# Turning softmax probabilities: one VectorE transpose and sixteen SBUF to SBUF transfers per block in place of sixteen VectorE transposes

### What does this kernel compute?

```python
def xattn(x, ctx, mask, bias, ln_weight, wq, wk, wv, wout):   # fp32
    xn = rmsnorm(layernorm(x)) * ln_weight
    q, k, v = heads(xn @ wq.T), heads(ctx @ wk.T), heads(ctx @ wv.T)   # [8, 128, 32, 128]
    p = softmax(where(mask, q @ k^T + bias, -inf)); p = where(mask, p, 0)
    return layernorm(x) + (p @ v) @ wout.T
x = x + xattn(...)
y = layernorm(x)
out = x + y @ W.T + b + sum_e softmax(q_e . k_e / sqrt(32)) * (y @ A_e.T) @ Bm_e.T    # 8 experts, rank 16
```

### Which lines change?

`turn_probs` on VectorE becomes a single transpose of the 128x512 tile: each 32x32 square is turned in place on its own 32 partitions, and written to a new tile, `blocks_t`. SyncE then issues 16 transfers a block, each of 32 partitions with 512 bytes, that take the squares to their partitions in `probs_t`. Four semaphores, one for each group of 32 destination partitions, count them; TensorE waits for all four and reads `probs_t` in pieces of 32 columns. VectorE waits for the transfers of the block before, since they read `blocks_t`. The last four blocks are turned by TensorE as before. SyncE's, VectorE's and TensorE's loops over groups are unrolled (the other engines keep theirs), and a scratch size of the build is set to 8192.

```diff
+        blocks_t = sb("blocks_t", [P, HALF * P], F32)
...
+        blocks_turned = sem("blocks_turned")
+        moved = [sem(f"moved{k}") for k in range(P // SQUARE)]
...
             # SyncE
+            def turn_squares(s, j):
+                if isinstance(s, int) and s >= BLOCKS - NB:
+                    return
+                sp.wait_ge(blocks_turned, s + 1)
+                if s > 0:
+                    sp.wait_ge(pv_done, s)
+                for k in range(P // SQUARE):
+                    for q in range(P // SQUARE):
+                        sp.dma_start(probs_t[SQUARE * k:SQUARE * (k + 1), P * q:P * (q + 1)],
+                                     blocks_t[SQUARE * q:SQUARE * (q + 1), P * k:P * (k + 1)]).then_inc(moved[k], 16)
             def step(g, p):
+                s0 = NB * g
                 if exists(g + 2):
                     sp.wait_ge(w_lo_done[QK1], g + 2)
                     load(QK1, g + 2)
+                turn_squares(s0, 0)
                 if exists(g + 3):
                     sp.wait_ge(w_lo_done[WV], g + 3)
                     load(WV, g + 3)
...
+                turn_squares(s0 + 1, 1)
...
                 if exists(g + 1):
                     sp.wait_ge(w_lo_done[WO], g + 1)
                     load(WO, g + 1)
+                turn_squares(s0 + 2, 2)
...
                 if exists(g + 3):
                     sp.wait_ge(w_lo_done[QK0], g + 3)
                     load(QK0, g + 3)
+                turn_squares(s0 + 3, 3)
...
-            per_group(sp, step)
+            for g in range(G):
+                step(g, g % 2)
...
             # VectorE, turn_probs
                 dve.wait_ge(probs_ready, s + 1)
                 if not isinstance(s, int) or s > 0:
-                    dve.wait_ge(pv_done, s)
-                to = probs_t[:, :].rearrange("p (b q) -> p b q", b=HALF)
-                for q in range(0, P, SQUARE):
-                    for k in range(0, P, SQUARE):
-                        t = nc.vector.transpose(to[k:k + SQUARE, :, q:q + SQUARE], pr[q:q + SQUARE, :, k:k + SQUARE])
-                t.then_inc(probs_turned, 1)
+                    for k in range(P // SQUARE):
+                        dve.wait_ge(moved[k], 64 * s)
+                nc.vector.transpose(blocks_t[:, :].rearrange("p (k b q) -> p k b q", k=P // SQUARE, b=HALF),
+                                    pr.rearrange("p b (k c) -> p k b c", c=SQUARE)).then_inc(blocks_turned, 1)
...
             # TensorE, probs_v
-                if isinstance(s, int) and s > BLOCKS - NB:
+                from_blocks = not isinstance(s, int) or s <= BLOCKS - NB
+                turned = probs_t[:, :].rearrange("p (c b q) -> p c b q", c=P // SQUARE, b=HALF)
+                if not from_blocks:
                     pe.wait_ge(pt_copied, s - (BLOCKS - NB))
                 else:
-                    pe.wait_ge(probs_turned, s)
+                    for k in range(P // SQUARE):
+                        pe.wait_ge(moved[k], 64 * s)
...
-                                  probs_t[:, P * i:P * (i + 1)], start=True, stop=True)
+                                  turned[:, :, i, :] if from_blocks else probs_t[:, P * i:P * (i + 1)],
+                                  start=True, stop=True)
...
-    nc = bacc.Bacc("TRN2", target_bir_lowering=False, num_devices=1)
+    nc = bacc.Bacc("TRN2", target_bir_lowering=False, num_devices=1, dynamic_dma_scratch_size=8192)
```

More of the change, by code:

```diff
@@ L194, in build @@
         probs_ready = sem("probs_ready")
-        probs_turned = sem("probs_turned")
+        blocks_turned = sem("blocks_turned")
+        moved = [sem(f"moved{k}") for k in range(P // SQUARE)]
         pt_done = sem("pt_done")
@@ L286, in step @@
                     sp.dma_start(fq_raw, f_wq).then_inc(fq_in, 16)
+                turn_squares(s0 + 1, 1)
+                if isinstance(g, int) and g == G - 2:
                     sp.wait_ge(w_lo_done[QK0], G)
@@ L735, in step @@
                         dve.wait_ge(resid_done, B)
-            per_group(dve, step)
+            for g in range(G):
+                step(g, g % 2)
             def normalise(b):
@@ L989, in step @@
                         output_pair(s - 3, j, p, g + 1)
-            per_group(pe, step)
+            for g in range(G):
+                step(g, g % 2)
             turn_probs(BLOCKS, 0)
```

### Where does the old version spend its time?

How to read it: one execution, slowest core, us unless ns; L and a number is a source line. 1 busy time by engine, 2 the same in 40 slices (tenths; PEclk the granted TensorE clock), 3 DMA queues, 4 the chain that set the end, 5 groups by cost and what they waited for, 6 DMA issues and landing times.

```text
span 911.0 us, 14655 instructions
## 1 busy us (share of the span) xinstructions
PE 896.1 (98%) x5264; PEld 792.9 (87%) x5264; DVE 720.9 (79%) x1826; ACT 345.4 (38%) x905; POOL 106.1 (12%) x97
## 2 busy tenths in 40 slices
PE   6989999999999999999999999999999999999998
PEld 5879888888888888888888888888888888888997
DVE  5899877877787778877787778777887778797764
ACT  4444433333343434343333334343434333434222
POOL 1251110111001110111011100111011101110221
PEclk9999999999999999999999999999999999999999
DMA  8212111110111011110111011101111111010001
GB/s 294 93 49 74 38 38 47 53 47 23 52 46 52 25 50 46 52 35 34 52 46 52 23 52 46 52 24 45 52 46 39 36 53 47 26 53 5 12 35 47
DMA packets 20238, 45.36 MB, mean 50 GB/s; under 512 B 2288, under 2 KB 4464, under 8 KB 19952
## 3 DMA queue, kind: packets, MB, share of 16 engines
q1 hardware_dynamic: 20208, 44.97, 15.1%
HBM read 42.86 MB, written 2.10 MB: 49 GB/s over the span
## 4 chain that ended last, share of the span: by engine, by line
PE 90%; DVE 6%; issue 2%; DMA 1%; POOL 0%; ACT 0%; SPq 0%; POOLq 0%
PE ps_v L828 6%; PE ps_v L827 6%; PE ps_v L826 6%; PE ps_o L826 6%; PE ps_pv L941 6%; PE ps_q L827 6%; PE ps_q L826 6%; PE ps_k L827 6%; PE ps_k L826 6%; PE ps_q L828 6%; PE ps_k L828 6%; PE ps_o L827 6%; PE ps_o L828 6%; PE ps_s L895 6%; DVE probs_t L691 1%
## 5 line engine op out<-in xcount | busy, mean ns | idle before, releaser
L691 DVE STREAM_TRANSPOSE probs_t<-probs 32x128 f32<-32x128 f32 x960 | 290.2, 302 | 12.3
L512 ACT ACTIVATE probs<-probs,neg_max 128x128 f32<-128x128 f32 x256 | 99.8, 391 | 220.0 <-DVE neg_max L706 220.0
L342 POOL TENSOR_TENSOR bias_mask<-bias_sb,mask_neg 128x512 f32<-128x512 f32 x64 | 75.8, 1186 | 692.1 <-DVE probs L703 692.1
L826 PE MATMUL ps_v<-wv_hi,c_hi 128*128 128x256 f32 x512 | 145.6, 284 | 1.5 <-DVE wv_lo L573 1.5
L703 DVE TENSOR_TENSOR probs<-ps_s,bias_mask 128x512 f32<-128x512 f32 x64 | 44.3, 692 | 129.4 <-PE ps_s L895 129.2
L828 PE MATMUL ps_v<-wv_hi,c_lo 128*128 128x256 f32 x512 | 145.6, 284 | 0.0
L827 PE MATMUL ps_v<-wv_lo,c_hi 128*128 128x256 f32 x512 | 145.5, 284 | 0.0
L826 PE MATMUL ps_q<-x_hi,wqk_hi 128*128 128x512 f32 x252 | 103.4, 410 | 0.4 <-DVE wqk_lo L573 0.4
L826 PE MATMUL ps_k<-c_hi,wqk_hi 128*128 128x512 f32 x252 | 103.2, 410 | 0.0
L826 PEld LDWEIGHTS ps_v<-wv_hi,c_hi 128*128 128x128 f32 x512 | 98.8, 193 | 4.2 <-DVE wv_lo L573 1.9
L827 PEld LDWEIGHTS ps_v<-wv_lo,c_hi 128*128 128x128 f32 x512 | 98.8, 193 | 2.3
(11 more groups left out here) (158 smaller groups left out, 1521.1 us busy)
## 6 DMA issues: line engine op xcount, KB each, us to landing
raw<-wk SPq DMA_DIRECT2D x32, 256.0 KB, 2.9
raw<-wv SPq DMA_DIRECT2D x16, 512.0 KB, 3.3
raw<-wq SPq DMA_DIRECT2D x32, 256.0 KB, 2.6
raw<-wo SPq DMA_DIRECT2D x16, 512.0 KB, 3.4
resid<-x SPq DMA_DIRECT2D x2, 1024.0 KB, 10.6
bias_sb<-bias SPq DMA_DIRECT2D x16, 128.0 KB, 3.2
out<-resid SPq DMA_DIRECT2D x8, 256.0 KB, 2.0
v_sb<-ctx_t SPq DMA_DIRECT2D x4, 256.0 KB, 3.9
```

Source lines behind the costliest of these rows:

```text
L342: nc.gpsimd.tensor_tensor(bias_mask[:, j % 2], one, mask_neg[:, HALF * half:HALF * (half + 1), :], ALU.add).then_inc(bm_ready, 1)
L512: e = nc.scalar.activation(probs[:, j % 2, i, :], probs[:, j % 2, i, :], ACT.Exp, bias=neg_max[:, j % 2, i:i + 1], accum_out=row_sum[:, j ...
L691: t = nc.vector.transpose(to[k:k + SQUARE, :, q:q + SQUARE], pr[q:q + SQUARE, :, k:k + SQUARE])
L826: pe.matmul(o, lh, rh, start=(n == 0), stop=False)
```

### How long did it take before?

| what | value |
|---|---|
| time, median of 2 runs | 911.46 us (910.52 to 912.41) |
| span of the profiled execution | 911.0 us |
| PE (TensorE matmul) busy | 896.1 us, 98% |
| DVE (VectorE) busy | 720.9 us, 79% |
| ACT (ScalarE) busy | 345.4 us, 38% |
| 32x32 transposes on DVE, 960 of them | 290.2 us, 302 ns each |
| PE's share of the chain that ended last | 90% (DVE 6%) |
| weight loads of PE for probabilities times v waiting for the transposes | 4.3 us, 3 times |
| DVE waiting for the scores | 129.2 us, 56 times |
| share of 16 DMA engines busy with the hardware queue | 15.1% |

### Did it help?

Slower: a run takes 17.7% more time than it did.

| kernel | time, median us | profiled span us | DVE busy | PE busy |
|---|---|---|---|---|
| before | 911.46 | 911.0 | 720.9 (79%) | 896.1 (98%) |
| after | 1073.61 (1072.06 to 1075.15) | 1070.3 | 478.5 (45%) | 927.3 (87%) |

The ratio is 1.177, with a 95% interval of 1.1737 to 1.1804: slower by 162 us. VectorE was relieved of 242 us of work, and the time rose.

A forecast was written before the change was run, and what follows sets the result against it. TensorE, 98% busy, was taken as the bound, its work unchanged. Transpose 1, issues 5.7 and landing 2.0 made 8.7 us plus a few tenths, inside the 9.7 us window, hence 914 us, range 905 to 978.

The forecast's parts named there:

- no change: Whole kernel: 914 us expected, no change that matters; chance of staying within 2% given as 0.55.
- there is next to nothing to win from a lighter VectorE: VectorE's saving of about 4 us a block is off the path; at most a few microseconds of transpose waits won.
- the deadline: TensorE wants the turned block at 470.61, transposes begin at 460.92: 9.7 us window, new chain 8.7 to 9.5 us.
- the term for the issues: SyncE's fifteen further issues a block, 0.38 us apiece making 5.7 us, or 0.43 us apart.
- The 0.38: SyncE's pace per issue used in the 8.7 us sum; one issue was read as 0.33 to 0.38 us long.
- One transpose takes about 1 us: VectorE's single transpose, four times as wide as the old ones: at most 1.3 us, likely about 1.
- the landing 2.0 to 2.9: Landing of a block's last transfer, after SyncE's issues: 2.0 to 2.9 us, taken from larger transfers.
- Slower at worst to 980 us: Chain of 10.65 us plus 0.2 makes TensorE wait 1.15 us in 60 blocks; slower by over 2% given 0.42.
- The loads of weights are issued before the squares and should not hold them up.: In each slot of SyncE's issues, weight loads go ahead of the squares and should not delay them; no size given.

### Why was the prediction wrong?

The prediction was 914 us, with a range of 905 to 978, and "no change" as the likeliest case. Measured was 1073.6, against 911.5 before. The main cause is the sixteen issues of a block, one behind the other on SyncE and 0.63 us apart: 10.0 us of issuing in a chain of 12.2 us, for which the kernel before leaves a window of 9.7. With the same bytes in four issues the kernel took 915.1 us.

- "TensorE bounds the kernel, and there is next to nothing to win from a lighter VectorE." Right. With the transfers taken out and all else of the change kept, the kernel took 913.6 us with VectorE 79% busy; with four wide transfers in place of sixteen (which leave the squares on their own partitions) it took 915.1 us with VectorE 52% busy.
- "What can be lost is the deadline: transpose, sixteen issues, landing, against a window of 9.7 us." Right as a mechanism. From the transpose's start to the product's weight loads, where the window ends, the chain was 12.22 us. With the same bytes in four issues the loss was gone (915.1 us); with sixteen issues of a quarter of the bytes it stayed whole (1072.0 us).
- "Two issues stand 0.38 to 0.43 us apart, and a transfer with a quarter of the rows is issued no slower." This is the step that failed: the term for the issues. It took the pace of loads from HBM for transfers from SBUF to SBUF. Here an issue held SyncE for 0.59 us, and they stood 0.63 us apart: fifteen of them are 9.42 us in place of the 6.45 that 0.43 gives. Sixteen transfers of the same shape, read from a weight in HBM instead of the turned squares, took 0.42 us each and 7.27 us together, and the kernel 954.3 us; and neither rows (0.60 us with 128 of them) nor bytes (0.59 us with a quarter) moved the pace. So the number taken from the kernel before was about right for its own kind of transfer and wrong for this one. The 0.38 was a misreading besides: it is the length of one issue, while the starts of the two stand 0.43 apart, and starts are what add up. And 914 us left no margin: even with the issues at the pace of HBM the kernel was 4.6% slower than before.
- "One transpose takes about 1 us, the landing 2.0 to 2.9." Measured were 0.70 and 1.75: both terms were somewhat too long, which hid a part of the error.
- "Slower at worst to 980 us, with a wait of 1.15 us in each of 60 blocks." Too small for the same reason. A plain overrun of the window would be 12.22 - 9.69 = 2.5 us a block. The most common block of the middle lost only 1.8 us, because the chain closes into a ring: the product's result is copied by ScalarE and VectorE, and VectorE's transpose of the next block comes straight behind these copies, 2.44 us after the product's weight loads began instead of 3.18. Putting the transpose ahead of VectorE's copy gave 1016.8 us. Nor were the blocks alike: the first four and the last groups lost 54 us, which the forecast did not price apart. That 60 waits of 2.5 us would come near the measured 162 us is chance.
- "The loads of weights are issued before the squares and should not hold them up." True of the middle, where no load stands on the chain. But the other way round the squares held up loads, which the prediction did not look at. In the last groups ScalarE waited for the weights of the final stage, whose issues stood behind the squares in SyncE's order. The waits of the kernel after (us in total, times, longest) have:

```profile
ACT c_hi L429 <- DMA raw<-f_a: 16.3, 1, 16.3
ACT x_hi L429 <- DMA raw<-f_w: 14.6, 1, 14.6
...
ACT wv_hi L429 <- DMA raw<-f_wq: 9.6, 1, 9.6
```

On the chain, the work of ScalarE or VectorE on each of these weights stands ahead of the exponential or the scaling of the probabilities in the same block, and so delays the next squares; the last groups lost 33 us in all. The first four blocks lost 21 us more, because TensorE has less to do there (10 to 10.7 us a block before) and the ring has its full length at once. In both stretches TensorE's granted clock was lower as well, 0.84 and 0.85 against 1.00 before (with four wide transfers, where most of these waits are gone, 1.00 and 0.98), and what that added was not separated. The part that the order of the issues has in those 33 us was read from the trace and not tried alone.

Two pages of the Trainium skill bear on this. The Trainium skill's page "DMA: Bandwidth & Descriptors", section "Issuing engines are not separate DMA queues", says that initiating DMAs on several engines only saves the time of the sequencer, "which is usually small relative to the DMA itself". The trace agrees with the first half: with the issues shared by SyncE and ScalarE the kernel came down from 1073.6 to 932.5 us. The second half did not hold here: 0.59 us is a third of the 1.75 us from the last issue's start to its landing, and landings overlap while issues do not, so a block has 10.0 us of issuing and one landing behind it.

The Trainium skill's page "Perfetto Trace Analysis", section "What 'DMA-bound' means", names an issuing engine whose track is solid with DMA slices as one of the ways to be bound by DMA. The trace comes near that: SyncE's issues fill 10.0 us of a block's 14.7 and 51% of the chain, while the hardware queue fills 18.9% of the sixteen DMA engines. The same section says that large descriptors are what matters then. Here the size of the rows made no difference between 128 and 512 bytes (1072.0 and 1073.6 us); larger rows were not tried, and what took the loss away was the number of transfers, four instead of sixteen. Section "DMA Optimizations" of that page of the Trainium skill says that balancing the transfers over several issuing engines may help, and the run with ScalarE (932.5 us) agrees.

### What carries over to other kernels?

Count the issues, not the bytes, before a small on-chip move goes on the path: the number of transfers times the distance between the starts of two issues of the same kind (same source and destination memory), plus one landing, must fit the window between the producer and the consumer. Take the window from the trace, and look whether the consumer's result feeds the producer again, since then the sum is the period of a ring. And put work on a queue only after asking what else stands behind it in that queue's order.

### What did the runs show of the hardware?

- An issue of a transfer from SBUF to SBUF held the issuing engine for 0.59 to 0.61 us when it followed another, with 32 or 128 rows and with 128 or 512 bytes a row; from HBM to SBUF, with 32 rows of 512 bytes, for 0.42 us. Their starts stood 0.63 and 0.46 us apart. The first of a series from SBUF took 0.51 us. Why the source matters no run here shows.
- SyncE and ScalarE issued side by side, at 0.59 and 0.61 us an issue; SyncE's 0.59 is what it took alone. ScalarE alone was not measured.
- Now and then one issue took much longer: fifteen on the chain of the kernel after took 0.84 to 1.80 us, mostly 46 to 76 us apart. The kernels with four wide transfers and with transfers out of HBM have such issues as well (up to 1.94 and 1.79 us). The cause stays open.
- The transpose in 32x32 squares of the whole 128x512 tile took 0.70 us as one instruction; sixteen instructions of 32x128 took 5.04 us in the kernel before.
